# The expert stage of a two-layer network in half units, with bias products one at a time and the second half's residual added by TensorE

## The chip, the cores and the metric

The kernel runs on one core of a Trainium2 chip. The metric is the device time of one launch in microseconds. The engines are TensorE (PE in the rows, with PEld for its weight loads), VectorE (DVE), ScalarE (ACT), GpSimd (POOL) and SyncE (SP), which issues the transfers.

## The reference

Two blocks work on x of shape 16 x 24 x 24 x 32. The first adds a focal modulation and a recurrent layer, the second a two-way state-space scan and a mixture of experts. The change lies in the last of these, on 16 x 576 tokens t of 32 channels:

```python
def _L1_ffn_ref(x, router_w, router_b, expert_w, expert_b):
    B, N, D, C, E, K = (8, 2048, 32, 32, 8, 2)
    router_probs = jax.nn.softmax(x @ router_w + router_b, axis=-1)
    top_p, top_i = jax.lax.top_k(router_probs, K)
    top_p = top_p / jnp.sum(top_p, axis=-1, keepdims=True)
    expert_out = jnp.einsum('bnd,edc->bnec', x, expert_w) + expert_b
    gathered = jnp.take_along_axis(expert_out, top_i[..., None], axis=2)
    return jnp.einsum('bnk,bnkc->bnc', top_p, gathered)
...
t = _to_tokens(x)
t = t + _L1_ffn_ref(_ln_t(t), L1_ffn_router_w, L1_ffn_router_b, L1_ffn_expert_w, L1_ffn_expert_b)
```

## The kernel before

Channels lie on partitions: four groups g of four images j, so that partition 32 g + c holds channel c, and an image row has L = 576 tokens. X is the residual stream, XN the normed tokens, both 128 x (4 x 576). PS is the accumulator memory with 8 banks of 512 words per partition. The order on each engine is the order of the code; semaphores alone join the engines.

The expert stage works in 16 units k = (a, e): a is one of the two halves of the tokens (HALF = 288), e one of the eight experts. All eight experts are computed for every token, with a weight of zero for those not chosen. A unit has three steps:

- `spread_w(k, u)`, TensorE, L1357: for u = 0 and 1 each two matmuls of 32 rows by 128 columns, which copy expert e's weight of every token onto the 32 channel partitions (banks 0 to 3).
- `weigh_x(k, u)`, VectorE, L1028: the spread weights times XN, 128 x 576 for each u, into one of three buffers XW.
- `experts(k)`, TensorE, L391 in the helper `strips`: sixteen matmuls of 32 x 32 tiles, which multiply XW by the expert's matrix and add into banks 4 to 7 over the eight experts of a half.

TensorE issues the two spreads of unit k + 1 ahead of the experts of unit k. The spreads wait for the products of unit k that free their banks, the experts wait for both products of their unit. After experts 4 and 12, `biases(a)` (L1374) adds the experts' biases by four 128 x 128 matmuls. When the eight experts of half 0 are through, VectorE adds the residual (`sum_y`, L1034: bank plus X into YC, for two pairs of images v), and TensorE starts on half 1's experts only when both sums have left the banks (`summed_y`). `turn_y` (L1042) transposes YC into YT by 32 x 32 blocks, and SyncE stores each turned pair of images by four transfers (L525). At the end of half 1 the order on VectorE is sum, transpose, sum, transpose.

Ahead of the stage VectorE works out the router's two best experts per token, with the transpose of L1020 as the last step, while TensorE runs short series of multiplications on an idle buffer (`keep_warm`, L398).

Of the kernel before, what the change touches and what calls it, by code (L numbers as in the profile page):

```python
# [6 lines left out]
B, H, W, C = 16, 24, 24, 32  # L7
L = H * W
HALF = L // 2
BLOCK = 144  # L10
BLOCKS = L // BLOCK
GROUPS = 4
J = B // GROUPS
# [22 lines left out]
EX = 8  # L36
# [3 lines left out]
RUN = HALF // 32  # L40
# [27 lines left out]
def build_program(nc, x_in, main_in, front_in, rows_in, experts_in, toeplitz_in, out):  # L68
# [3 lines left out]
    with ctx:  # L72
# [13 lines left out]
        X = sb("residual", [128, N])  # L86
# [10 lines left out]
        PS = ctx.enter_context(nc.psum_tensor("banks", [128, 8, BANK], f32))  # L97
# [3 lines left out]
        def big(cols):  # L101
            v = BIG[:, pos[0]:pos[0] + cols]
            pos[0] += cols
            assert pos[0] <= 4 * T2
            return v
# [40 lines left out]
        STD4, STDT = big(SPAN), big(SPAN)  # L146
        WT, WB = big(L), big(L)
        XW = [big(GROUPS * HALF) for _ in range(3)]
        YC, YT = ([big(J * HALF) for _ in range(2)] for _ in range(2))
        assert pos[0] <= 2 * T2  # L150

        SQ = RING[:, 0:N]
# [20 lines left out]
        def par(name):  # L173
            return PM[:, MAIN_AT[name]]
# [4 lines left out]
        def epar(name):  # L179
            return EWB[:, MOE_AT[name]]  # L180
# [192 lines left out]
        def halves(t, a):  # L373

            return t.rearrange("p (y c) -> p y c", y=J)[:, :, a * HALF:(a + 1) * HALF]
# [10 lines left out]
        def strips(bank, weights, src, start, stop):  # L386

            for r in range(GROUPS):
                rows = slice(C * r, C * (r + 1))
                for c in range(GROUPS):  # L390
                    last = nc.tensor.matmul(PS[C * c:C * (c + 1), bank(r), 0:HALF], weights(r)[rows, :], src(rows, c),  # L391
                                            start=start, stop=stop)
            return last
# [345 lines left out]
        def _(dve):  # L739
# [282 lines left out]
            def weigh_x(k, u):  # L1022
                a, e = UNITS[k]
                gs = slice(2 * u, 2 * u + 2)
                dve.wait_ge(w_spread, 2 * k + u + 1)
                if k >= 3:
                    dve.wait_ge(ex_mm, k - 2)
                nc.vector.tensor_tensor(XW[k % 3].rearrange("p (g t) -> p g t", g=GROUPS)[:, gs, :], PS[:, gs, 0:HALF],  # L1028
                                        halves(XN, a)[:, gs, :], ALU.mult).then_inc(weighed_x, 1)

            def sum_y(a, v):
                js = slice(2 * v, 2 * v + 2)
                dve.wait_ge(ex_mm, EX * (a + 1))
                nc.vector.tensor_tensor(YC[a].rearrange("p (j t) -> p j t", j=J)[:, js, :],  # L1034
                                        PS[:, 4 + 2 * v:6 + 2 * v, 0:HALF], halves(X, a)[:, js, :],
                                        ALU.add).then_inc(summed_y, 1)

            def turn_y(a, v):
                js = slice(2 * v, 2 * v + 2)
                dve.wait_ge(summed_y, 2 * a + v + 1)  # L1040
                runs = YC[a].rearrange("p (j r i) -> p j i r", j=J, i=RUN)
                nc.vector.transpose(YT[a].rearrange("p (j i c) -> p j i c", j=J, i=RUN)[:, js], runs[:, js]).then_inc(turned_y, 1)  # L1042

            for k in range(len(UNITS)):
                for u in range(2):
                    weigh_x(k, u)
                if k == 2:
                    nc.vector.tensor_tensor(t3(S2), t3(PR), over(share), ALU.mult).then_inc(weights_set, 1)
                    dve.wait_ge(weights_set, 1)
                    nc.vector.transpose(WB, S2).then_inc(turned_b, 1)  # L1050
                if k == EX:
                    sum_y(0, 0)
                    sum_y(0, 1)
                if k in (EX + 1, EX + 2):
                    turn_y(0, k - EX - 1)
            for v in range(2):
                sum_y(1, v)
                turn_y(1, v)


# [1 line left out]
        def _(pe):  # L1062
# [295 lines left out]
                                            WT[rows, a * HALF:(a + 1) * HALF], start=True, stop=True)  # L1358
                last.then_inc(w_spread, 1)

            def experts(k):
                a, e = UNITS[k]
                pe.wait_ge(weighed_x, 2 * k + 2)
                if k == EX:
                    pe.wait_ge(summed_y, 2)
                xw = XW[k % 3]
                last = strips(lambda r: 4 + r, lambda r: epar("ew")[:, e * C:(e + 1) * C],
                              lambda rows, c: xw[rows, c * HALF:(c + 1) * HALF], e == 0, e == EX - 1)
                last.then_inc(ex_mm, 1)

            def biases(a):
                pe.wait_ge(turned_b, 1)
                for j in range(J):
                    nc.tensor.matmul(PS[:, 4 + j, 0:HALF], epar("bj")[:, j * 128:(j + 1) * 128],  # L1374
                                     WB[:, a * HALF:(a + 1) * HALF], start=False, stop=False)

            pe.wait_ge(experts_loaded, 16)
            pe.wait_ge(turned_w, 1)
            for u in range(2):
                spread_w(0, u)  # L1380
            for k in range(len(UNITS)):
                if k + 1 < len(UNITS):
                    for u in range(2):
                        spread_w(k + 1, u)
                experts(k)
                if k % EX == 4:
                    biases(k // EX)


def lay_out(inputs):  # L1390
# [139 lines left out]
```

## Time and profile before

| | us |
|---|---|
| median of 3 runs | 779.62 |
| the 3 runs | 778.64, 779.62, 783.67 |
| span of the profiled execution | 781.5 |
| expert stage, from its first matmul (732.25) to the span's end | 49.3 |

The trace is of one execution, whose span, from the first to the last instruction, is its own time; it lies between the second and the third of the runs. A row of a timeline gives a start and a busy time in us from the span's start, then engine, line, operation, names and the number of records. An fp32 matmul makes two records, one for each of its passes. Matmuls of one block overlap, and their ends are modelled, so blocks are best measured from start to start. "Idle before" is in square brackets, with what ended it. PEclk is the share of TensorE's clock that was granted: 1.00 is 2.4 GHz, 0.50 is 1.2 GHz.

### The profile page before, as it was taken

What the parts mean: (1) busy time and instruction counts of PE and PEld (TensorE: products, weight loads), DVE (VectorE), ACT (ScalarE), POOL (GpSimd) and SP (SyncE); (2) the same over time, 40 slices, a digit from 0 to 9 for tenths busy, and PEclk for the clock granted to TensorE, in tenths of its full rate; (3) what the DMA queues carried; (4) which work ended last, traced back from release to release, by engine and by line L of the source; (5) the groups of instructions that cost most, each with busy time, mean ns of one, the idle gap of its engine ahead of it and who ended that gap; (6) DMA issues with size and microseconds to landing.
All of it is one profiled execution on the core that took longest, in us unless ns stands there. A gap on an engine that the chain in (4) does not pass through costs nothing. (4 is left out here: it accounts for less than half of the span.)

```text
span 781.5 us, 14062 instructions
## 1 busy us (share of the span) xinstructions
PE 637.7 (82%) x5604; PEld 402.9 (52%) x5610; DVE 621.7 (80%) x669; ACT 363.4 (47%) x569; POOL 470.1 (60%) x239
## 2 busy tenths in 40 slices
PE   7899769995767888788788789789789787786595
PEld 4788426663424555455455555456455554552242
DVE  3356875324139999999999999999999999977774
ACT  2042216663665556556556556556556564322000
POOL 2000000001108999999999999999999999970000
PEclk9899979997986999999999999999999999998687
DMA  9500000000049779779779778887877887810002
GB/s 367 231 3 3 2 2 1 1 1 2 10 116 235 200 199 233 194 196 234 196 203 223 205 202 214 212 201 209 220 198 204 222 207 193 226 24 1 1 15 48
DMA packets 35489, 110.43 MB, mean 141 GB/s; under 512 B 6816, under 2 KB 8992, under 8 KB 35040
## 3 DMA queue, kind: packets, MB, share of 16 engines
q1 hardware_dynamic: 35200, 108.71, 52.4%
q8 instruction: 44, 0.72, 0.4%
q0 software_dynamic: 224, 0.83, 0.3%
q14 instruction: 21, 0.17, 0.1%
HBM read 105.97 MB, written 3.54 MB: 140 GB/s over the span
## 5 line engine op out<-in xcount | busy, mean ns | idle before, releaser
L563 POOL TENSOR_TENSOR ring<-ring,big 128x1152 f32<-128x1152 f32 x74 | 193.5, 2626 | 7.7 <-DVE ring L937 7.7
L196 PE MATMUL banks<-ring,main_params 128*128 128x288 f32 x592 | 173.9, 423 | 0.6 <-POOL ring L563 0.6
L706 ACT ACTIVATE big<-big,small 128x576 f32<-128x576 f32 x192 | 142.8, 766 | 28.8 <-DVE ring L937 15.8
L925 DVE TENSOR_TENSOR banks<-banks,big 128x576 f32<-128x576 f32 x192 | 141.8, 746 | 8.4 <-PE banks L1277 8.3
L937 DVE TENSOR_TENSOR_SCAN ring<-big,banks 128x576 f32<-128x576 f32 x111 | 146.4, 1344 | 1.5
L1276 PE MATMUL banks<-big,selectors 96*128 96x512 bf16 x192 | 73.4, 393 | 63.3 <-DVE ring L937 32.9
L196 PEld LDWEIGHTS banks<-ring,main_params 128*128 128x128 f32 x592 | 105.2, 191 | 36.1 <-issue 4.0
L539 POOL COPY big<-normed 128x288 f32<-128x288 f32 x8 | 3.0, 429 | 184.4 <-DVE normed L465 184.4
L563 POOL TENSOR_TENSOR normed<-normed,big 128x1152 f32<-128x1152 f32 x36 | 94.3, 2627 | 0.7 <-DVE normed L937 0.6
L196 PE MATMUL banks<-normed,main_params 128*128 128x288 f32 x288 | 83.5, 420 | 0.0
L706 ACT ACTIVATE banks<-big,small 128x576 f32<-128x576 f32 x64 | 47.5, 743 | 77.4 <-DVE ring L937 44.4
L1276 PEld LDWEIGHTS banks<-big,selectors 96*128 96x128 bf16 x192 | 18.6, 97 | 112.0 <-DVE ring L937 52.3
L937 DVE TENSOR_TENSOR_SCAN normed<-big,banks 128x576 f32<-128x576 f32 x54 | 71.4, 1344 | 0.8
L556 POOL TENSOR_TENSOR ring<-big 128x576 f32<-128x576 f32 x37 | 52.0, 1406 | 14.4 <-DMA big<-bc_rows 14.4
L196 PE MATMUL banks<-big,main_params 128*128 128x288 f32 x208 | 59.6, 416 | 0.0
L196 PEld LDWEIGHTS banks<-normed,main_params 128*128 128x128 f32 x288 | 51.0, 190 | 16.7 <-issue 1.9
L1189 PE MATMUL banks<-big,main_params 128*128 128x90 f32 (+4 forms) x208 | 51.6, 367 | 0.2
L398 PE MATMUL banks<-idle 128*128 128x128 bf16 (+1 forms) x166 | 44.5, 324 | 7.4 <-DVE big L997 2.6
L932 DVE TENSOR_TENSOR_SCAN ring<-banks,ring 128x576 f32<-128x576 f32 x37 | 49.8, 1345 | 0.0
L563 POOL TENSOR_TENSOR big<-big 128x1152 f32<-128x1152 f32 x18 | 47.2, 2625 | 0.3 <-DVE big L932 0.3
L196 PEld LDWEIGHTS banks<-big,main_params 128*128 128x128 f32 x208 | 37.3, 190 | 12.0 <-issue 0.9
L611 ACT ACTIVATE big<-banks 128x90 f32<-128x90 f32 (+4 forms) x104 | 34.6, 333 | 18.6 <-PE banks L1189 12.9
(192 smaller groups left out, 995.0 us busy)
## 6 DMA issues: line engine op xcount, KB each, us to landing
big<-bc_rows SPq DMA_DIRECT2D x256, 288.0 KB, 4.4
big<-bc_rows SPq DMA_DIRECT2D x128, 144.0 KB, 4.5
big<-toeplitz_in SPq DMA_DIRECT2D x1, 3584.0 KB, 24.5
big<-toeplitz_in SPq DMA_DIRECT2D x1, 2560.0 KB, 15.3
bc_rows<-big SPq DMA_DIRECT2D x16, 144.0 KB, 3.7
big<-toeplitz_in SPq DMA_DIRECT2D x1, 1536.0 KB, 10.2
residual<-x_in SPq DMA_DIRECT2D x2, 576.0 KB, 5.8
out<-big SPq DMA_DIRECT2D x16, 72.0 KB, 1.8
```

What stands on the lines that cost most here:

```text
L196: last = nc.tensor.matmul(PS[rows, 2 * p + a, 0:HALF], lhsT, rhs[:, bass.ds(at + a * HALF, HALF)], start=start, stop=stop, skip_group_chec ...
L398: nc.tensor.matmul(PS[:, bank, 0:cols], IDLE[:, 0:128], IDLE[:, 0:cols], start=True, stop=True)
L539: nc.gpsimd.tensor_copy(there, XN[:, j * L + a * HALF:j * L + (a + 1) * HALF][:, ::-1]).then_inc(turned, 1)
L556: nc.gpsimd.tensor_tensor(SLOT[n % SLOTS], BT[m % 3], DTX[n // DS % 2], ALU.mult).then_inc(u_pool, 1)
L563: nc.gpsimd.tensor_tensor(slots, slots, CT[k % 5], ALU.mult).then_inc(weighted, 1)
L611: nc.scalar.activation(at_step(YP, k, 1, images_of(h)), step_place(k, h), ACT.Sigmoid).then_inc(rec_y[h], 1)
L706: nc.scalar.activation(out, DT[b % 3], ACT.Exp, scale=ANEG[:, s:s + 1]).then_inc(decay_set, 1)
L925: nc.vector.tensor_tensor(u, u, DTX[n // DS % 2], ALU.mult).then_inc(u_dve, 1)
L932: nc.vector.tensor_tensor_scan(slot, place, slot, 0.0, ALU.mult, ALU.add).then_inc(scanned, 1)
L937: nc.vector.tensor_tensor_scan(slot, DECAY[m % 3], place, 0.0, ALU.mult, ALU.add).then_inc(scanned, 1)
L1189: nc.tensor.matmul(step_place(k, h), par("vt"), at_step(YP, k, 0, images_of(h)), start=False, stop=True, skip_group_check=True).then_inc(r ...
L1276: nc.tensor.matmul(PS[:, 2 * place, :], lhsT, SPLIT[b % 4][:, 0:BANK], start=True, stop=True)
```

## The change

The unit of work on TensorE becomes half a unit. `experts(k, u)` issues eight of the sixteen tiles, those of two of the four image columns c, as soon as the product (k, u) is there, and signals by half; the spread (k + 1, u) stands ahead of it. VectorE's wait for a free XW buffer goes by the same half. The four bias matmuls of a half are placed one behind each of four half expert blocks (`ASIDE`). For half 1 the residual is added by TensorE: four matmuls of the identity with X, two behind each half of unit 14; `sum_y` remains for half 0 only, with one buffer YC, and `turn_y` reads half 1 straight from the accumulators.

```diff
--- before.py
+++ after.py
@@ -146,7 +146,7 @@
         STD4, STDT = big(SPAN), big(SPAN)
         WT, WB = big(L), big(L)
         XW = [big(GROUPS * HALF) for _ in range(3)]
-        YC, YT = ([big(J * HALF) for _ in range(2)] for _ in range(2))
+        YC, YT = big(J * HALF), [big(J * HALF) for _ in range(2)]
         assert pos[0] <= 2 * T2
 
         SQ = RING[:, 0:N]
@@ -1024,22 +1024,26 @@
                 gs = slice(2 * u, 2 * u + 2)
                 dve.wait_ge(w_spread, 2 * k + u + 1)
                 if k >= 3:
-                    dve.wait_ge(ex_mm, k - 2)
+                    dve.wait_ge(ex_mm, 2 * (k - 3) + u + 1)
                 nc.vector.tensor_tensor(XW[k % 3].rearrange("p (g t) -> p g t", g=GROUPS)[:, gs, :], PS[:, gs, 0:HALF],
                                         halves(XN, a)[:, gs, :], ALU.mult).then_inc(weighed_x, 1)
 
-            def sum_y(a, v):
+            def sum_y(v):
                 js = slice(2 * v, 2 * v + 2)
-                dve.wait_ge(ex_mm, EX * (a + 1))
-                nc.vector.tensor_tensor(YC[a].rearrange("p (j t) -> p j t", j=J)[:, js, :],
-                                        PS[:, 4 + 2 * v:6 + 2 * v, 0:HALF], halves(X, a)[:, js, :],
+                dve.wait_ge(ex_mm, 2 * EX)
+                nc.vector.tensor_tensor(YC.rearrange("p (j t) -> p j t", j=J)[:, js, :],
+                                        PS[:, 4 + 2 * v:6 + 2 * v, 0:HALF], halves(X, 0)[:, js, :],
                                         ALU.add).then_inc(summed_y, 1)
 
             def turn_y(a, v):
                 js = slice(2 * v, 2 * v + 2)
-                dve.wait_ge(summed_y, 2 * a + v + 1)
-                runs = YC[a].rearrange("p (j r i) -> p j i r", j=J, i=RUN)
-                nc.vector.transpose(YT[a].rearrange("p (j i c) -> p j i c", j=J, i=RUN)[:, js], runs[:, js]).then_inc(turned_y, 1)
+                if a == 0:
+                    dve.wait_ge(summed_y, v + 1)
+                    runs = YC.rearrange("p (j r i) -> p j i r", j=J, i=RUN)[:, js]
+                else:
+                    dve.wait_ge(ex_mm, 2 * EX * 2)
+                    runs = PS[:, 4 + 2 * v:6 + 2 * v, 0:HALF].rearrange("p j (r i) -> p j i r", i=RUN)
+                nc.vector.transpose(YT[a].rearrange("p (j i c) -> p j i c", j=J, i=RUN)[:, js], runs).then_inc(turned_y, 1)
 
             for k in range(len(UNITS)):
                 for u in range(2):
@@ -1049,12 +1053,11 @@
                     dve.wait_ge(weights_set, 1)
                     nc.vector.transpose(WB, S2).then_inc(turned_b, 1)
                 if k == EX:
-                    sum_y(0, 0)
-                    sum_y(0, 1)
+                    sum_y(0)
+                    sum_y(1)
                 if k in (EX + 1, EX + 2):
                     turn_y(0, k - EX - 1)
             for v in range(2):
-                sum_y(1, v)
                 turn_y(1, v)
 
 
@@ -1358,33 +1361,46 @@
                                             WT[rows, a * HALF:(a + 1) * HALF], start=True, stop=True)
                 last.then_inc(w_spread, 1)
 
-            def experts(k):
+            def experts(k, u):
                 a, e = UNITS[k]
-                pe.wait_ge(weighed_x, 2 * k + 2)
-                if k == EX:
+                if k == EX and u == 0:
                     pe.wait_ge(summed_y, 2)
-                xw = XW[k % 3]
-                last = strips(lambda r: 4 + r, lambda r: epar("ew")[:, e * C:(e + 1) * C],
-                              lambda rows, c: xw[rows, c * HALF:(c + 1) * HALF], e == 0, e == EX - 1)
+                for r in range(GROUPS):
+                    rows = slice(C * r, C * (r + 1))
+                    for c in (2 * u, 2 * u + 1):
+                        last = nc.tensor.matmul(PS[C * c:C * (c + 1), 4 + r, 0:HALF], epar("ew")[rows, e * C:(e + 1) * C],
+                                                XW[k % 3][rows, c * HALF:(c + 1) * HALF], start=e == 0, stop=e == EX - 1)
                 last.then_inc(ex_mm, 1)
 
-            def biases(a):
+            def biases(a, j):
                 pe.wait_ge(turned_b, 1)
-                for j in range(J):
-                    nc.tensor.matmul(PS[:, 4 + j, 0:HALF], epar("bj")[:, j * 128:(j + 1) * 128],
-                                     WB[:, a * HALF:(a + 1) * HALF], start=False, stop=False)
+                nc.tensor.matmul(PS[:, 4 + j, 0:HALF], epar("bj")[:, j * 128:(j + 1) * 128],
+                                 WB[:, a * HALF:(a + 1) * HALF], start=False, stop=False)
+
+            def residual(j):
+                nc.tensor.matmul(PS[:, 4 + j, 0:HALF], par("ident"), X[:, j * L + HALF:(j + 1) * L],
+                                 start=False, stop=False)
+
+            ASIDE = {(EX - 4 + i // 2 + EX * a, i % 2): [("bias", a, i)] for a in range(2) for i in range(J)}
+            LAST = 2 * EX - 2
+            for j in range(J):
+                ASIDE.setdefault((LAST, j // 2), []).append(("residual", 1, j))
 
             pe.wait_ge(experts_loaded, 16)
             pe.wait_ge(turned_w, 1)
             for u in range(2):
                 spread_w(0, u)
             for k in range(len(UNITS)):
-                if k + 1 < len(UNITS):
-                    for u in range(2):
+                for u in range(2):
+                    if k + 1 < len(UNITS):
                         spread_w(k + 1, u)
-                experts(k)
-                if k % EX == 4:
-                    biases(k // EX)
+                    pe.wait_ge(weighed_x, 2 * k + u + 1)
+                    experts(k, u)
+                    for kind, a, j in ASIDE.get((k, u), ()):
+                        if kind == "bias":
+                            biases(a, j)
+                        else:
+                            residual(j)
 
 
 def lay_out(inputs):
```

On TensorE, at the stage's first units. L1357 is the spread, L391 the experts, `banks` the accumulators, `experts` the table of expert weights; x8 counts matmuls in a row. Before:

```order
L1357 MATMUL banks<-big,experts 128x288 x8
L391 MATMUL banks<-big,experts 32x288 x16
L1357 MATMUL banks<-big,experts 128x288 x4
L391 MATMUL banks<-big,experts 32x288 x16
L1357 MATMUL banks<-big,experts 128x288 x4
L391 MATMUL banks<-big,experts 32x288 x16
```

After, where L1360 is the spread and L1371 the experts:

```order
L1360 MATMUL banks<-big,experts 128x288 x6
L1371 MATMUL banks<-big,experts 32x288 x8
L1360 MATMUL banks<-big,experts 128x288 x2
L1371 MATMUL banks<-big,experts 32x288 x8
L1360 MATMUL banks<-big,experts 128x288 x2
L1371 MATMUL banks<-big,experts 32x288 x8
L1360 MATMUL banks<-big,experts 128x288 x2
L1371 MATMUL banks<-big,experts 32x288 x8
```

Each pair of a whole spread and sixteen expert tiles became two pairs of half the size.

On TensorE again, from the biases of half 1 (L1374 before) to the end. Before:

```order
L391 MATMUL banks<-big,experts 32x288 x16
L1374 MATMUL banks<-big,experts 128x288 x4
L1357 MATMUL banks<-big,experts 128x288 x4
L391 MATMUL banks<-big,experts 32x288 x16
L1357 MATMUL banks<-big,experts 128x288 x4
L391 MATMUL banks<-big,experts 32x288 x32
```

After, with the biases on L1377 and the residual on L1381:

```order
L1371 MATMUL banks<-big,experts 32x288 x8
L1377 MATMUL banks<-big,experts 128x288
L1360 MATMUL banks<-big,experts 128x288 x2
L1371 MATMUL banks<-big,experts 32x288 x8
L1377 MATMUL banks<-big,experts 128x288
L1360 MATMUL banks<-big,experts 128x288 x2
L1371 MATMUL banks<-big,experts 32x288 x8
L1381 MATMUL banks<-residual,main_params 128x288 x2
L1360 MATMUL banks<-big,experts 128x288 x2
L1371 MATMUL banks<-big,experts 32x288 x8
L1381 MATMUL banks<-residual,main_params 128x288 x2
L1371 MATMUL banks<-big,experts 32x288 x16
```

The four biases stand apart, each behind a half block (two of them stand above these rows), and two pairs of matmuls on `residual`, which is X, are new.

On VectorE, the last rows of the program: L1028 is the product, L1034 the sum, L1042 the transpose. Before:

```order
L1042 STREAM_TRANSPOSE big<-big 128x576
L1028 TENSOR_TENSOR big<-banks,normed 128x576 x2
L1042 STREAM_TRANSPOSE big<-big 128x576
L1028 TENSOR_TENSOR big<-banks,normed 128x576 x10
L1034 TENSOR_TENSOR big<-banks,residual 128x576
L1042 STREAM_TRANSPOSE big<-big 128x576
L1034 TENSOR_TENSOR big<-banks,residual 128x576
L1042 STREAM_TRANSPOSE big<-big 128x576
```

After, where the transpose is on L1046:

```order
L1028 TENSOR_TENSOR big<-banks,normed 128x576 x2
L1046 STREAM_TRANSPOSE big<-big 128x576
L1028 TENSOR_TENSOR big<-banks,normed 128x576 x2
L1046 STREAM_TRANSPOSE big<-big 128x576
L1028 TENSOR_TENSOR big<-banks,normed 128x576 x10
L1046 STREAM_TRANSPOSE big<-banks 128x576 x2
```

Two sums are gone from the end, and the last two transposes read `banks`.

## Rows read from the trace of the kernel before

**Rows 1.** The page's first line.

```profile
span 781.5 us, 14062 instructions
```

**Rows 2.** Chain of waits in order of time, 728 to 782 us: start, us, what.

```profile
734.43 2.00 PE banks L1357 x8
736.42 1.19 PE banks L391 x32
...
758.25 1.19 PE banks L391 x32
...
773.14 0.93 PE banks L391 x32
774.07 0.02 issue
```

**Rows 3.** Stretches by clock: us; PE, PEld, DVE, ACT, POOL busy (records); PEclk, DMA.

```profile
726.10:739.60 13.50, 6.91 (x90) 2.67 (x88) 9.25 (x15) 0.00 (x0) 0.00 (x0) 0.50 0.01 1
739.70:756.70 17.00, 15.56 (x306) 7.25 (x292) 13.01 (x19) 0.00 (x0) 0.00 (x0) 1.00 0.01 2
756.80:766.90 10.10, 10.10 (x160) 3.57 (x156) 7.28 (x11) 0.00 (x0) 0.00 (x0) 0.50 0.26 60
767.00:774.00 7.00, 6.65 (x136) 3.10 (x120) 3.32 (x5) 0.00 (x0) 0.00 (x0) 1.00 0.01 2
```

**Rows 4.** Groups by line, 732 to 782 us: busy us, mean ns | idle before.

```profile
L1028 DVE TENSOR_TENSOR big<-banks,normed 128x576 f32<-128x576 f32 x32 | 22.7, 750 | 13.5 <-PE banks L1357 13.5
L1357 PE MATMUL banks<-big,experts 32*128 32x288 f32 x128 | 21.4, 583 | 7.5 <-DVE big L1020 5.8 <-DVE big L1028 1.5
```

**Rows 5.** Timeline at the full clock: start, us, engine, line.

```profile
741.75 1.38 DVE L1028 TENSOR_TENSOR big<-banks,normed 128x576 f32<-128x576 f32 x2
743.18 0.30 PEld L1357 LDWEIGHTS banks<-big,experts 32*128 32x128 f32 x4 [0.36 <-DVE big L1028]
743.87 0.23 PEld L391 LDWEIGHTS banks<-big,experts 32*32 32x32 f32 x32 [0.39 <-issue]
744.57 0.53 PEld L1357 LDWEIGHTS banks<-big,experts 32*128 32x128 f32 x8 [0.47 <-DVE big L1028]
```

**Rows 6.** Timeline at the lower clock.

```profile
735.09 0.50 PEld L1357 LDWEIGHTS banks<-big,experts 32*128 32x128 f32 x4 [0.16 <-DVE big L1028]
736.35 0.28 PEld L391 LDWEIGHTS banks<-big,experts 32*32 32x32 f32 x32 [0.76 <-issue]
...
758.17 1.26 PE L391 MATMUL banks<-big,experts 32*32 32x288 f32 x32
759.37 0.54 PEld L1357 LDWEIGHTS banks<-big,experts 32*128 32x128 f32 x8 [0.92 <-DVE big L1028]
760.65 0.30 PEld L391 LDWEIGHTS banks<-big,experts 32*32 32x32 f32 x32 [0.75 <-issue]
```

**Rows 7.** Timeline, four tiles of 128 rows by 32 columns, lower clock.

```profile
714.49 1.22 PE L1332 MATMUL banks<-normed,main_params 128*32 128x288 f32 x8
```

**Rows 8.** Timeline, the biases of half 0.

```profile
746.18 2.21 PE L1374 MATMUL banks<-big,experts 128*128 128x288 f32 x8
748.32 0.31 PEld L1357 LDWEIGHTS banks<-big,experts 32*128 32x128 f32 x8 [0.39 <-issue]
```

**Rows 9.** Timeline, the sums of half 0 and the experts behind them.

```profile
754.12 1.41 DVE L1034 TENSOR_TENSOR big<-banks,residual 128x576 f32<-128x576 f32 x2
755.68 0.78 PE L391 MATMUL banks<-big,experts 32*32 32x288 f32 x32 [0.67 <-DVE big L1034]
```

**Rows 10.** Timeline, VectorE: sums and last transpose, and one from the accumulators.

```profile
715.84 0.48 DVE L989 STREAM_TRANSPOSE big<-banks 128x288 f32<-128x288 f32 x1 [1.69 <-PE banks L1332]
...
774.09 0.76 DVE L1034 TENSOR_TENSOR big<-banks,residual 128x576 f32<-128x576 f32 x1 [1.01 <-PE banks L391]
...
776.01 0.72 DVE L1034 TENSOR_TENSOR big<-banks,residual 128x576 f32<-128x576 f32 x1
776.76 1.20 DVE L1042 STREAM_TRANSPOSE big<-big 128x576 f32<-128x576 f32 x1
```

## The prediction

> **What bounds the kernel now.** The span [rows 1] is read first only for its end: the change touches nothing before the expert stage, so only the last 49 us count. In the chain of waits from the stage's first multiplication on [rows 2], the reader is to see TensorE following on TensorE: a spread (L1357), then an expert block (L391), with VectorE's products (L1028) only now and then between them. The stretches by clock [rows 3] say why: TensorE is busy for most of each, and in the third one for all of it, at a granted clock of 0.50, which is its level of 1.2 GHz; in the second and fourth it has 1.00, the level of 2.4 GHz. The grouped rows [rows 4] agree: VectorE spends 22.7 us on its 32 products and waits 13.5 us for spreads. So TensorE bounds the stage, and VectorE has room.
>
> The next question is what a TensorE block costs, from one block's start to the next one's. At the full level [rows 5] sixteen expert tiles run side by side: the block that starts at 743.87 is followed at 744.57, which is 0.70 us. The half spread that starts at 743.18 has two matmuls only, and the block behind it starts at 743.87: 0.69 us. Half the work took as long. At the lower level [rows 6] a half spread starts at 735.09 and its successor at 736.35, 1.26 us; a whole spread starts at 759.37 and its successor at 760.65, 1.28 us; the expert block of 758.17 takes 1.20 us until 759.37. A group of four tiles instead of sixteen [rows 7], also at the lower level, shows 1.22 us of busy time, where the sixteen-tile block at 758.17 shows 1.26 [rows 6]. A block therefore costs its two passes and the switch to the next, hardly its number of tiles.
>
> **The change part by part.** *Half units.* Before, a unit is on TensorE one spread of four matmuls (two halves that overlap when VectorE is done in time) and one expert block of sixteen. After, it is four blocks in series: half spread, half experts, half spread, half experts. The two kinds use different tile shapes and share cells, so each must end before the next. From 734.43, where unit 1's first half spread starts in either kernel, to the last expert block there are 30 half spreads and 32 half expert blocks. At the lower level a half spread is 1.26 us. No row shows a half expert block; it lies between 0.60 (half of 1.20, if time went with tiles) and 1.20 (as the sixteen); I take 1.20, since four tiles [rows 7] took as long as sixteen. That is 30 x 1.26 = 37.8 and 32 x 1.20 = 38.4 us. At the full level: 30 x 0.69 = 20.7 and 32 x 0.70 = 22.4 us.
>
> *Bias products one at a time.* The four together take 746.18 to 748.32, 2.14 us for eight passes [rows 8]. A lone one ends in a switch each time: two passes of a 128-column weight, as a half spread has them, so 0.69 at the full and 1.26 at the lower level; eight of them are 5.5 or 10.1 us, where two groups of four took 4.3.
>
> *Residual on TensorE.* Four matmuls in two pairs. A pair is a lone one plus two passes; a further bias matmul costs (2.14 - 0.69) / 3 = 0.48 at the full level, about twice that at the lower: 1.17 or 2.2 us a pair, 2.3 or 4.4 together. All of it lies on the path, since TensorE sets the pace.
>
> *The wait for the first half's sums.* Unit 8's first expert block still waits for two sums, 1.41 us on VectorE [rows 9], about 1.6 with the signals. The half spread placed in that gap hides 0.69 or 1.26 of it, so 0.9 or 0.3 us stay. VectorE's wait for expert blocks three units back became a wait by half; it was not binding and is not.
>
> *The tail.* The two sums of the second half go, and the transposes read the accumulators. Before, sum and transpose alternate, from 774.07 [rows 2] to 776.76 + 1.20 = 777.96 [rows 10], 3.9 us; the sums' two shares, 0.76 and 0.72, go. A transpose of this size out of the accumulators is not in the trace; a plain one of half the size took 0.48 [rows 10], so 0.96 below, and twice 1.20 above; I take 1.20, the same permuted shape from SBUF. The tail gains 1.5 us; the stores behind it, 3.5 us, stay.
>
> *Which clock.* This decides the size. Before the rise at 739.7, TensorE ran whole blocks, all sixteen tiles filled, one behind the other; the same before the rise at 767 [rows 2, 3, 6]. Shortly before the fall at 756.7 it waited for the sums [rows 9]. When the stage begins the level is the lower one, after a stretch in which TensorE was busy for half the time [rows 3], and what comes before the stage is untouched. In the new order no block fills all tiles, but for biases and residuals that stand between half-filled ones. Nothing that preceded a rise occurs in it, so I take the lower level for the whole stage.
>
> Sum at the lower level: 37.8 + 38.4 + 10.1 + 4.4 + 0.3 = 91.0 us from 734.43, where before it was 774.07 - 734.43 = 39.6. That is +51.4, less 1.5 in the tail: +49.9. The profiled execution's span of 781.5 becomes 831.4. That span lies inside the range of the three timed runs and 1.9 above their median of 779.62; on the median the forecast is **829.5**.
>
> What the Trainium skill says on gaps would change the size. In the third stretch TensorE was busy for 10.10 of 10.10 us at 0.50 [rows 3]. Its page "TensorE: Matmul & The Clock Gate" (section "Why this matters for your kernels") advises against idle gaps between bursts, to avoid throughput drops within a kernel. By that alone the new stage, which hardly pauses, would come to hold the full level and the sum would be that of the second rival. The trace agrees in part only: the gap at the sums came before a fall, but ten gapless microseconds did not come with the full level.
>
> **The rivals.** *Mixed clock:* the shares stay as now. From 734.43 to 774.07 the lower level holds until 739.7 and from 756.7 to 767.0, 15.5 of 39.6 us, a share of 0.39. The full-level sum is 20.7 + 22.4 + 5.5 + 2.3 + 0.9 = 51.8. The stage takes 1 / (0.61 / 51.8 + 0.39 / 91.0) = 62.2 us, +22.6 - 1.5 = +21, or 801. For it: the clock moved three times in this stage [rows 3]. Against it: the rises came behind whole blocks.
>
> *Full clock:* 51.8 - 39.6 - 1.5 = +10.7, or 790. TensorE has hardly a pause then; against it stands the third stretch.
>
> *Halves overlap, and the kernel is faster:* the place is the border between a half spread on rows 0 to 63 and a half expert block, whose tiles on rows 64 to 127 find free cells. If they started there, a half block would cost half: 0.35 each, 30 x 0.35 + 32 x 0.35 + 5.5 + 2.3 + 0.9 = 30.4 us at the full level, -9.2 - 1.5 = -10.7, or 769; VectorE's 22.7 us of products [rows 4] and its few other steps would then be close behind TensorE. At the lower level the same is 30 x 0.63 + 32 x 0.60 + 10.1 + 4.4 + 0.3 = 52.9, and with the present shares of clock 36.5, or 775. The kernel gets faster from the point where a pair, half spread and half expert block, costs under 1.05 us at the full level or 0.85 at the lower (39.6 + 1.5 us, less biases, residuals and the wait, over 31 pairs); in series a pair costs 1.39 or 2.46. Against it [rows 5]: the products that release the expert block of 743.87 ended at 741.75 + 1.38 = 743.13, and the spread then running used rows 64 to 127 alone; its tiles on rows 0 to 63 still started only when that spread was through, 0.74 us later.
>
> The Trainium skill, "TensorEngine Tiling (Array Packing)", section "Key Properties", has a rule for this rival: tiles operate independently, and different tiles can load weights and multiply in parallel. By it the time would be that rival's 769. The trace speaks against it at a border of shapes, by the 0.74 us above; the same section's rule that a change of tiling mode drains the engine is the one that the row bears out.
>
> **How the numbers follow.** Lower clock throughout 0.68 (829.5); mixed 0.12 (801); full 0.08 (790); overlap with the full clock 0.06 (769), with the present shares 0.04 (775); nothing measurable 0.02. About 1% is what a measurement of this kernel tells from no change, 771.8 to 787.4. Faster by over 1% is the overlap at full clock and a little of its neighbour, 0.07; within 1% is the rest of that, no change, and the lower edge of the full-clock case, 0.07; slower 0.86. The range takes the first two cases with their bounds: half expert blocks at 0.60 would give 829.5 - 19.2 = 810, mixed 801 less its own few us gives the lower end of 795; transposes at twice the price add 2.4 and a spread at 1.28 adds 0.6, with a block or two more for the switch, the upper end of 836.
>
> **What would show it.** After: granted clock 0.50 from 732 us to the stage's end; half spreads and half expert blocks in turn at some 2.4 us a pair; VectorE's products waiting for spreads at nearly every unit; lone biases of about 1.26 us; two transposes of 1.2 us last, with no sum before them. Pairs under 1.05 us would prove the overlap; pairs of 1.4 us at 1.00 the full clock. The forecast fails if a half block costs less than a whole one by much, or if the clock rises behind half-filled blocks.

## The result, and the profile after

The changed kernel takes **826.74 us** (median of 4 runs, 825.9 to 827.61), the kernel before 779.13 (median of 4): a ratio of 1.0606, 95% interval 1.0573 to 1.0639. The forecast was 829.5: a loss of 49.9 us, where 47.6 were measured.

The page of the changed kernel: its first line, and the granted clock over the span in 40 slices of 20.6 us. The last five slices hold the expert stage.

```profile
span 824.5 us, 14076 instructions
...
PEclk9999989978969999999999999999999999855555
```

The stretch from the router's arithmetic to the stage's end, by clock; columns as in [rows 3].

```profile
721.60:817.00 95.40, 88.97 (x636) 29.01 (x634) 35.39 (x48) 0.00 (x0) 0.00 (x0) 0.50 0.03 7
817.10:820.40 3.30, 0.99 (x33) 0.23 (x32) 1.45 (x2) 0.00 (x0) 0.00 (x0) 1.00 0.10 23
```

TensorE was granted 1.2 GHz for 95 us, though it was busy for 88.97 of them, and nearly without a pause from the stage's first spread at 728.3 on. The groups by line, which answer to [rows 4] (L1360 is the spread, L1371 the experts, L1028 VectorE's products):

```profile
L1360 PE MATMUL banks<-big,experts 32*128 32x288 f32 x128 | 41.2, 762 | 6.0 <-DVE big L1020 5.2 <-DVE big L1028 0.8
L1371 PE MATMUL banks<-big,experts 32*32 32x288 f32 x512 | 37.1, 666 | 0.4 <-DVE big L1034 0.4
L1028 DVE TENSOR_TENSOR big<-banks,normed 128x576 f32<-128x576 f32 x32 | 24.1, 756 | 57.2 <-PE banks L1360 57.2
```

VectorE waited 57.2 us for spreads where it waited 13.5. The mean of a spread matmul rose from 583 to 762 ns, the stage from the first spread to the span's end from 49.3 to 824.5 - 728.3 = 96.2 us. The timeline of the first units, which answers to [rows 5, 6]; starts tell the length of a block:

```profile
728.32 1.34 PE L1360 MATMUL banks<-big,experts 32*128 32x288 f32 x8 [5.18 <-DVE big L1020]
...
730.50 1.33 PE L1360 MATMUL banks<-big,experts 32*128 32x288 f32 x4 [0.84 <-DVE big L1028]
...
732.90 0.50 PEld L1360 LDWEIGHTS banks<-big,experts 32*128 32x128 f32 x4 [0.92 <-DVE big L1028]
734.16 0.22 PEld L1371 LDWEIGHTS banks<-big,experts 32*32 32x32 f32 x16 [0.76 <-issue]
734.27 0.76 DVE L1028 TENSOR_TENSOR big<-banks,normed 128x576 f32<-128x576 f32 x1 [1.64 <-PE banks L1360]
735.30 0.50 PEld L1360 LDWEIGHTS banks<-big,experts 32*128 32x128 f32 x4 [0.92 <-DVE big L1028]
736.55 0.22 PEld L1371 LDWEIGHTS banks<-big,experts 32*32 32x32 f32 x16 [0.76 <-issue]
```

A half spread lasts from 732.90 to 734.16, 1.26 us, the half expert block behind it until 735.30, 1.14, and the next pair starts 2.40 us after this one. VectorE's product starts when the spread is through and ends long before the next one. One lone bias, and the sums between the halves, which answer to [rows 8, 9]:

```profile
796.02 0.50 PEld L1377 LDWEIGHTS banks<-big,experts 128*128 128x128 f32 x2 [0.92 <-issue]
797.28 0.50 PEld L1360 LDWEIGHTS banks<-big,experts 32*128 32x128 f32 x4 [0.76 <-issue]
```

```profile
774.12 1.42 DVE L1034 TENSOR_TENSOR big<-banks,residual 128x576 f32<-128x576 f32 x2 [0.44 <-PE banks L1371]
...
775.68 1.21 PE L1371 MATMUL banks<-big,experts 32*32 32x288 f32 x16 [0.41 <-DVE big L1034]
```

The bias costs 1.26 us; the experts behind the sums wait 0.41. The end of the chain, which answers to [rows 10], and the two transposes:

```profile
810.73 2.22 PE banks L1381 x4
...
815.35 2.04 PE banks L1381 x4
817.39 0.89 PE banks L1371 x32
818.28 0.02 issue
```

```profile
818.30 1.45 DVE L1046 STREAM_TRANSPOSE big<-banks 128x576 f32<-128x576 f32 x2 [3.29 <-PE banks L1371]
```

The residual pairs take 2.22 and 2.04 us, the last two half expert blocks 0.89 together, and two transposes out of the accumulators 1.45.

### The profile page after: what moved, and what is told of

Its sections match the earlier page's. It is cut to its first block and busy times, and to the rows that moved or that the text cites. A ratio compares the mean times of both kernels' runs of the same rounds, so it can differ in the third digit from the quotient of the medians.

```text
span 824.5 us, 14076 instructions
## 1 busy us (share of the span) xinstructions
PE 685.5 (83%) x5612; PEld 413.0 (50%) x5618; DVE 621.0 (75%) x667; ACT 363.2 (44%) x569; POOL 469.9 (57%) x239
## 5 line engine op out<-in xcount | busy, mean ns | idle before, releaser
L1028 DVE TENSOR_TENSOR big<-banks,normed 128x576 f32<-128x576 f32 x32 | 24.1, 756 | 57.2 <-PE banks L1360 57.2
L1360 PE MATMUL banks<-big,experts 32*128 32x288 f32 x128 | 41.2, 762 | 6.0 <-DVE big L1020 5.2
```

The source lines that it names most:

```text
L1360: last = nc.tensor.matmul(PS[:, g, 0:HALF], epar("esel")[rows, e * 128:(e + 1) * 128], WT[rows, a * HALF:(a + 1) * HALF], start=True, stop ...
```

## The experiments

Theory: a half block costs as much as a whole one because the two block kinds do not overlap, and half-filled blocks are not followed by a rise of the clock. Rivals: the lone biases and the residual cost the time; the clock stays down for another reason; blocks follow in order whatever their shape. A ratio is to the kernel before, measured beside it on the same chip, with its 95% interval.

**The alternation undone.**

```diff
-                for u in range(2):
-                    if k + 1 < len(UNITS):
+                if k + 1 < len(UNITS):
+                    for u in range(2):
                         spread_w(k + 1, u)
+                for u in range(2):
                     pe.wait_ge(weighed_x, 2 * k + u + 1)
                     experts(k, u)
```

> The changed kernel with one thing undone: TensorE issues both half spreads of unit k + 1 one behind the other and then both half expert blocks of unit k; half signals, lone biases, residual on TensorE and the transposes from the accumulators stay. Theory (the alternation of block kinds is the cost, since a half-filled block takes as long as a whole one and the clock stays at 0.50 behind them): halves of one kind overlap again, so the stage goes back to about the pace of the kernel before; lone biases add 8 x 0.69 - 4.3 = 1.2 us, the residual 2.3, the tail gives back 1.1, so about 781.5, between 777 and 788 with the clock's moves. Rival (the half signals, the lone biases or the residual cost the time): it stays above 805.

Measured 780.95 us (10 runs), 1.0003 (0.9979 to 1.0028), as the theory had it. This one edit takes back the whole loss, and the half signals, the lone biases and the residual on TensorE are still there: the first rival falls. Two of its stretches, and a unit:

```profile
727.30:734.80 7.50, 6.55 (x88) 2.66 (x88) 3.56 (x6) 0.00 (x0) 0.00 (x0) 0.50 0.01 2
734.90:771.70 36.80, 34.49 (x592) 14.17 (x576) 23.78 (x33) 0.00 (x0) 0.00 (x0) 1.00 0.07 18
```

```profile
739.04 0.23 PEld L1371 LDWEIGHTS banks<-big,experts 32*32 32x32 f32 x32 [0.39 <-issue]
739.73 0.53 PEld L1360 LDWEIGHTS banks<-big,experts 32*128 32x128 f32 x8 [0.47 <-DVE big L1028]
```

The 32 records of the experts are the two half blocks together, and the next spread follows after 0.69 us: two half blocks of one kind cost one. The clock rose after 7.5 us of the stage and stayed.

**Half units alone.** Biases four in a row and the residual on VectorE, as before the change.

```diff
-            ASIDE = {(EX - 4 + i // 2 + EX * a, i % 2): [("bias", a, i)] for a in range(2) for i in range(J)}
-            LAST = 2 * EX - 2
-            for j in range(J):
-                ASIDE.setdefault((LAST, j // 2), []).append(("residual", 1, j))
+            ASIDE = {(4 + EX * a, 1): [("bias", a, j) for j in range(J)] for a in range(2)}
```

> The changed kernel with the half units alone: biases four in a row behind units 4 and 12 as before, the second half's residual added by VectorE as before. Theory: nearly all of the loss stays. At the clock of 0.50 the grouping takes 8 x 1.26 - 8.2 = 1.9 us off, the residual 4.4, the tail puts 1.1 back: about 821.5. Rival (biases and residual are what costs): under 800. A variant: four whole-array biases in a row are followed by a rise of the clock, as whole blocks were before, and each rise that lasts some 3 us takes 1.5 us off: 815 to 820.

Measured 799.98 us (4 runs), 1.024 (1.0194 to 1.0286): neither the 821.5 of the theory nor under 800 by any margin. The trace tells why:

```profile
723.70:761.10 37.40, 31.42 (x222) 10.93 (x222) 16.76 (x24) 0.00 (x0) 0.00 (x0) 0.50 0.00 1
761.20:791.70 30.50, 29.35 (x440) 11.01 (x438) 18.44 (x24) 0.00 (x0) 0.00 (x0) 1.00 0.09 21
```

```profile
756.65 4.21 PE L1374 MATMUL banks<-big,experts 128*128 128x288 f32 x8
760.79 0.92 PE L1357 MATMUL banks<-big,experts 32*128 32x288 f32 x4
...
762.28 0.30 PEld L1357 LDWEIGHTS banks<-big,experts 32*128 32x128 f32 x4 [0.47 <-issue]
762.96 0.18 PEld L1368 LDWEIGHTS banks<-big,experts 32*32 32x32 f32 x16 [0.39 <-DVE big L1028]
763.60 0.30 PEld L1357 LDWEIGHTS banks<-big,experts 32*128 32x128 f32 x4 [0.47 <-issue]
```

In the first stretch pairs take 2.40 us at 0.50. Then four biases, each filling the array, run for 4.1 us, the clock rises behind them, and from there pairs take 763.60 - 762.28 = 1.32 us to the end. The theory had this as its variant, but with rises of 3 us; it holds for 30. So half-filled blocks did not lose the full clock here; they only were not followed by it. That splits the loss anew: how much is the blocks, at the full clock, and how much the clock?

**The idle tiles filled.** Beside each half block, matmuls on the other half of the tiles write to accumulator columns that nobody reads.

```diff
+                if k >= 2 and k != EX + 1:
+                    for g in (2 - 2 * u, 3 - 2 * u):
+                        rows = slice(C * g, C * (g + 1))
+                        nc.tensor.matmul(PS[:, 4 + g, HALF:BANK], epar("esel")[rows, e * 128:(e + 1) * 128],
+                                         X[rows, 0:BANK - HALF], start=False, stop=False, skip_group_check=True)
...
+                if k % EX > 0:
+                    for r in range(GROUPS):
+                        rows = slice(C * r, C * (r + 1))
+                        for c in (2 - 2 * u, 3 - 2 * u):
+                            nc.tensor.matmul(PS[C * c:C * (c + 1), 4 + r, HALF:BANK], epar("ew")[rows, e * C:(e + 1) * C],
+                                             X[rows, 0:BANK - HALF], start=False, stop=False, skip_group_check=True)
```

> The changed kernel with the idle tiles of each half block filled: beside each half spread two further spread matmuls on the other two row groups, and beside each half expert block eight further tiles on the other two columns, with 224 columns instead of 288, writing to accumulator columns that nobody reads (left out in the first units of each half, where banks are handed over). The result is unchanged; the work added has no use. Theory (the loss is in part the clock, which stays at 0.50 behind half-filled blocks): the clock rises to 1.00 in the stage, pairs go from 2.40 to about 1.36 us, and with some 9 us at the lower level at the start the time is about 794, between 788 and 808 if it falls in between. Rival (the clock does not depend on how full blocks are, or stays for another reason): about 827 or, with the issue of the added matmuls, some us more.

Measured 796.44 us (5 runs), 1.0207 (1.0165 to 1.0248): some 30 us less than the changed kernel, for more work. The mean granted clock over the whole launch was 0.954 to 0.958 in all five, and 0.909 to 0.914 in the four runs of the changed kernel.

```profile
726.20:737.00 10.80, 9.96 (x112) 3.36 (x128) 3.73 (x6) 0.00 (x0) 0.00 (x0) 0.50 0.01 2
737.10:784.00 46.90, 45.91 (x1120) 18.55 (x1088) 24.94 (x33) 0.00 (x0) 0.00 (x0) 1.00 0.07 16
```

```profile
738.96 0.19 PEld L1361 LDWEIGHTS banks<-residual,experts 32*128 32x128 f32 x2 [0.47 <-issue]
...
740.36 0.19 PEld L1361 LDWEIGHTS banks<-residual,experts 32*128 32x128 f32 x2 [0.47 <-DVE big L1028]
```

The first filled block starts at 733.1, the clock has risen at 737.1, and pairs go to 740.36 - 738.96 = 1.40 us. The rival, a clock that does not depend on how full the blocks are, falls: the order of the blocks and their shapes are those of the changed kernel.

**One tile shape.** Each spread matmul of 32 x 128 becomes four of 32 x 32.

```diff
-                    last = nc.tensor.matmul(PS[:, g, 0:HALF], epar("esel")[rows, e * 128:(e + 1) * 128],
-                                            WT[rows, a * HALF:(a + 1) * HALF], start=True, stop=True)
+                    for c in range(GROUPS):
+                        at = e * 128 + C * c
+                        last = nc.tensor.matmul(PS[C * c:C * (c + 1), g, 0:HALF], epar("esel")[rows, at:at + C],
+                                                WT[rows, a * HALF:(a + 1) * HALF], start=True, stop=True)
```

> The changed kernel with each spread matmul of 32 rows by 128 columns cut into four of 32 x 32, the tile shape of the experts; order and all else stay. Theory (a change of tile shape makes a block wait for all of the one before): without it, tiles on free cells start at once, each cell then has two turns a unit instead of four, and the stage goes back to near the kernel before: 775 to 795. Rival (blocks follow in order whatever their shape, or by the cells that they share): pairs of 2.3 to 2.4 us at 0.50, a little less for weights of 32 columns, 820 to 827.

Measured 782.52 us (10 runs), 1.0028 (0.9998 to 1.0058): as the theory had it. The stage by clock, then one half unit (L1362 is the spread, L1373 the experts):

```profile
728.00:734.90 6.90, 6.05 (x144) 3.64 (x156) 3.33 (x5) 0.00 (x0) 0.00 (x0) 0.50 0.01 2
735.00:773.40 38.40, 34.90 (x917) 18.66 (x893) 24.84 (x34) 0.00 (x0) 0.00 (x0) 1.00 0.08 18
```

```profile
738.45 0.48 PE L1362 MATMUL banks<-big,experts 32*32 32x288 f32 x8 [0.92 <-DVE big L1028]
738.54 0.45 PE L1373 MATMUL banks<-big,experts 32*32 32x288 f32 x4
738.72 0.45 PE L1362 MATMUL banks<-big,experts 32*32 32x288 f32 x8
```

The experts' tiles start at 738.54, 0.09 us behind the spread's first pass and ahead of its second at 738.72. With two shapes no such start occurs: there the experts follow 0.69 us later at the same clock [rows 5]. So order and dependencies allow the overlap, and the shape forbids it. The clock rose as well, 6.9 us into the stage, as it did with the idle tiles filled. The weights got narrower with the shape; a gain from that is not told apart, but it could not move a start ahead of the spread's end.

**The full clock from the start.** TensorE multiplies on the idle buffer nearly until the stage begins, in the changed kernel and in the kernel before.

```diff
             keep_warm(10)
             pe.wait_ge(lg_sub, 1)
-            keep_warm(8)
+            keep_warm(18)
             pe.wait_ge(lg_second, 1)
-            keep_warm(6)
+            keep_warm(31)
```

> The changed kernel with longer runs of multiplications on the idle buffer while VectorE works out the router (18 and 31 in place of 8 and 6, the last filling the time up to the stage), so that the stage starts at the granted clock of 1.00; the stage itself is as changed. Theory (half-filled blocks are not followed by a rise, but the full clock holds behind them once it is there, as it did for 34 us with half units alone): the stage runs at 1.00 throughout, 31 pairs of 1.33 us, lone biases of 0.68, residual pairs of 1.17: about 789, between 786 and 794. This is the cost of the blocks alone; the rest of the loss, some 37 us, is the clock. Rival (the clock falls behind half-filled blocks): 800 to 827.

> The kernel before with the same longer runs of multiplications on the idle buffer. Theory: the stage's first 7.4 us, now at 0.50, run at 1.00, which saves 3 to 4 us, and the fall in the middle may stay: 773 to 777. Rival (the added multiplications delay the router or change nothing): 778 to 783.

The changed kernel then takes 790.17 us (5 runs), 1.0132 (1.0088 to 1.0177); the kernel before 777.96 (10 runs), 0.9956 (0.9928 to 0.9984), between what was expected (773 to 777) and its rival (from 778 on), so that it does not decide between them. The traced execution of the changed kernel was the shortest of the five, 786.47 us; its whole stage, and a lone bias, a half spread, a half expert block and the next bias in it:

```profile
726.90:778.00 51.10, 49.18 (x664) 18.68 (x664) 28.67 (x38) 0.00 (x0) 0.00 (x0) 1.00 0.06 13
```

```profile
740.54 0.30 PEld L1377 LDWEIGHTS banks<-big,experts 128*128 128x128 f32 x2 [0.47 <-issue]
741.23 0.30 PEld L1360 LDWEIGHTS banks<-big,experts 32*128 32x128 f32 x4 [0.39 <-DVE big L1028]
741.91 0.18 PEld L1371 LDWEIGHTS banks<-big,experts 32*32 32x32 f32 x16 [0.39 <-issue]
742.56 0.30 PEld L1377 LDWEIGHTS banks<-big,experts 128*128 128x128 f32 x2 [0.47 <-issue]
```

The clock is 1.00 throughout; a bias costs 0.69, a half spread 0.68, a half expert block 0.65 us. Of the loss of 47.6 us, 826.74 - 790.17 = 36.6 are the clock; the two times were taken beside kernels before that differ by 1.6 us. What is left is the blocks, with the lone biases and the residual. The ratio of 1.0132 sets it against a kernel before that runs in part at 0.50 itself; against the kernel before with the same warm start it is 790.17 - 777.96 = 12.2 us. In that kernel's traced execution, the longest of its ten (780.59 us), the clock still fell twice:

```profile
734.70:738.00 3.30, 3.30 (x48) 1.15 (x44) 2.52 (x4) 0.00 (x0) 0.00 (x0) 0.50 0.00 0
738.10:758.50 20.40, 18.90 (x370) 8.44 (x367) 16.27 (x23) 0.00 (x0) 0.00 (x0) 1.00 0.09 22
758.60:765.30 6.70, 6.70 (x81) 2.79 (x80) 2.86 (x4) 0.00 (x0) 0.00 (x0) 0.50 0.12 28
```

**The tail alone.** In the kernel before, TensorE adds the residual of half 1 behind unit 14, and the transposes read the accumulators.

```diff
                 if k % EX == 4:
                     biases(k // EX)
+                if k == 2 * EX - 2:
+                    for j in range(J):
+                        nc.tensor.matmul(PS[:, 4 + j, 0:HALF], par("ident"), X[:, j * L + HALF:(j + 1) * L],
+                                         start=False, stop=False)
```

> The kernel before with the change's last part alone: TensorE adds the second half's residual by four matmuls in a row behind unit 14, VectorE's two sums at the end go, and the last transposes read the accumulators; units and biases are as before. Theory: four matmuls of the whole array cost 2.1 us at 1.00 on TensorE's path, and the tail gives back 1.1, as the stores behind the first transposed pair set the end: 780.2, within 778.5 and 782. Rival (the tail gives back all of the two sums, 1.5 us, and two transposes that read faster, 0.9): 779, no change.

Measured 781.8 us (12 runs), 1.0011 (0.9988 to 1.0034): no difference that can be told. The terms are seen, though:

```profile
771.55 2.21 PE L1393 MATMUL banks<-residual,main_params 128*128 128x288 f32 x8
773.69 0.77 PE L391 MATMUL banks<-big,experts 32*32 32x288 f32 x32
774.64 1.45 DVE L1046 STREAM_TRANSPOSE big<-banks 128x576 f32<-128x576 f32 x2 [2.91 <-PE banks L391]
775.46 3.67 SPq L525 DMA_DIRECT2D out<-big  x8
```

The residual holds TensorE from 771.55 to 773.69, 2.14 us, and the span of 780.9 ends 6.3 us after the last experts, where it was 7.4 in the kernel before: 1.1 us back. The difference of the two is below what the runs vary by. This execution had the clock at 0.50 for the stage's first 17 us, with whole blocks throughout:

```profile
728.20:745.30 17.10, 16.14 (x210) 6.58 (x211) 9.86 (x14) 0.00 (x0) 0.00 (x0) 0.50 0.01 2
```

**Put together.** 32 x 32 spreads, biases and residual four in a row, the full clock from the start.

> The changed kernel with 32 x 32 spreads, biases four in a row behind units 4 and 12, the residual four in a row behind unit 14, and the longer runs on the idle buffer. Theory: blocks of one shape overlap and VectorE sets the pace at 1.6 us a unit, with two stops of some 2.5 us for the biases and one for the residual: about 772, between 769 and 776. Rival (the spreads in small tiles cost as much as they overlap): 776 to 781.

Measured 777.33 us (10 runs), 0.9954 (0.9926 to 0.9981): faster than both kernels, but the median is longer than expected (769 to 776) and lies in the rival's range (776 to 781); it is not told apart from the kernel before with the longer runs on the idle buffer, 0.9956. The traced execution, 774.25 us, is one of the shortest. At the full clock its 16 units, biases and residual take

```profile
726.50:765.80 39.30, 34.71 (x1048) 21.98 (x1048) 28.14 (x39) 0.00 (x0) 0.00 (x0) 1.00 0.08 19
```

39.3 us. Two units in a row:

```profile
727.47 1.42 DVE L1028 TENSOR_TENSOR big<-banks,normed 128x576 f32<-128x576 f32 x2 [0.96 <-PE banks L1362]
729.11 1.44 DVE L1028 TENSOR_TENSOR big<-banks,normed 128x576 f32<-128x576 f32 x2 [0.21 <-PE banks L1362]
```

A unit takes 729.11 - 727.47 = 1.64 us, as counted, where the changed kernel at the full clock needs two pairs of 1.33: the small spreads do overlap, and the rival's reason is not borne out. The terms named for the 772 leave out VectorE's other steps between the units, the two sums, two transposes and two steps for the biases, 5.4 us together. Why the median is 3 us above the traced execution is not shown.

## Why the prediction was right, and where its terms missed

| term | forecast | measured |
|---|---|---|
| half spread at 0.50 | 1.26 | 1.26 |
| half expert block at 0.50 | 1.20, between 0.60 and 1.20 | 1.14 |
| lone bias at 0.50 | 1.26 | 1.26 |
| residual pair | 2.2 | 2.22, 2.04 |
| wait at the sums | 0.3 | 0.41 |
| from unit 1's first half spread to the last experts | 91.0 | 818.28 - 730.50 = 87.8 |
| tail's gain | 1.5 | 1.2 |

**The half blocks.** The step that carried the forecast, that a block costs its two passes and a switch whatever the number of its tiles, held at both clocks wherever the next block had another shape. The half expert block was 0.06 us cheaper than taken, 1.8 us over 30. The two of unit 15 stand side by side with no spread between, and overlapped: 0.89 us, where 2.4 were counted. These two make the 3.2 us by which the stage was too long in the sum.

**The base.** The prediction set the span of 781.5 between the timed runs. A launch takes some 2 us longer than its span (826.47 for 824.5 in the changed kernel), so the traced execution is rather the longest of the three, 783.67. The forecast, the median plus 49.9, stays as it is.

**The clock.** That the stage runs at the lower level was right but for its last 1.2 us. The step "nothing that preceded a rise occurs in it" missed there: the residual pairs fill the array, and the clock rose at 817.1, towards the end of the second. The prediction also set the fall at 756.7 beside the wait for the sums. In the traces of the half units alone and of the changed kernel with the warm start, TensorE waits 0.99 us for the same sums at 1.00, and the clock stays: it held for 30 and for 51 us. In the changed kernel what decided was the level at which the stage begins. The page "TensorE: Matmul & The Clock Gate" of the Trainium skill (section "Why this matters for your kernels") advises against idle gaps between bursts; in the changed kernel TensorE was busy for 88.97 us at 0.50, with one wait of 0.41 after the first unit, so here that did not suffice, while the warm start, which cuts the gap ahead of the stage from 5.18 to 0.53 us, brought 36.6 us.

**The rivals.** The full clock was priced at 790, and 790.17 is what the changed kernel takes with the warm start. That they meet so closely is in part luck: in its trace the stretch of the sum, from unit 1's first half spread to the last experts, is 778.3 - 728.6 = 49.7 us, where 51.8 were counted. The mixed clock (801) did not occur in the changed kernel. It did with half units alone, and their 799.98 stands beside 801 by chance, as that kernel has its biases in fours, no residual on TensorE and other shares of the clock. The overlap did not occur with two shapes and does with one. The rule on mode switches (the Trainium skill, "TensorEngine Tiling (Array Packing)", section "Key Properties") agrees with both traces: 0.69 us behind the spread with two shapes, 0.09 us with one.

**The tail.** The sums went, and two transposes took 1.45 us instead of the 2.4 taken. The end came 1.2 us sooner after the last experts (824.5 - 818.3 = 6.2, where it was 781.5 - 774.1 = 7.4): the stores are issued from the first transposed pair on, eight in 3.7 us, and their end stood 5.4 us behind that pair in both kernels. What the second transpose saved is lost there.

What stays open is why the clock rises and falls when it does. Whole blocks ran for 10 us at 0.50 in the kernel before [rows 3] and for 17 in the last experiment but one before it rose, for 7 with the alternation undone. In the kernel before with the warm start it fell behind whole blocks at 734.7 and 758.6, while half-filled blocks kept it for 51 us.

## What to carry to other kernels

Before splitting a block of small-tile matmuls to start it sooner, look at what a block with fewer tiles costs in the trace: if two tile shapes alternate, as here, each turn costs the passes and the switch, whole or half. Give both steps one tile shape, or put blocks of one shape side by side. Look at the granted clock where a stage begins as well: half-filled blocks kept the level at which they started until four biases in a row or the second residual pair came, which fill the array, and some microseconds of idle multiplications ahead were worth 36.6 us, more than the order of the blocks at the full clock, 12.2. In the kernel before the same multiplications brought under 3 us.

## What the hardware showed that was not expected

The full clock held for 51 us behind half-filled blocks and did not come for 88.7 us (728.3 to 817.0) behind the same blocks when they began at the lower level. The lone biases among them fill the array for 1.26 us each and did not bring it; four biases in a row, 4.1 us, came before a rise.

A VectorE transpose of 128 x 576 fp32 words in the permuted order took 1.20 us out of SBUF (L1042, L1046 on `big`) and half of 1.45 out of the accumulators (L1046 on `banks`).
